# Last group's row tiles normalized one tile later, FFN units in another order, input loads moved in the queue

## The edit

In the last burst, tile `t - 1` is normalized in step `t`, after the sum of tile `t`; only tiles 0 to 3 are turned within the burst, and 4 to 7 are turned between the first FFN projections. The split of the weights of FFN block 1 (`gu_lo(1, 1)`) moves from step 2 of the burst to behind it. The first two FFN blocks run in the order (0, q 0), (1, q 0), (0, q 1), (1, q 1), for which `gu_at` gives the semaphore counts; ScalarE's and VectorE's programs are written out for blocks 0 to 3 accordingly, and `gu_hi(n)` waits for `fu_done` of `n * 2 - 1` instead of `n * 2 - 2`, for every block from 2 on. On the DMA queue the load of block `k + 3`'s input weights stands at the end of block `k`'s transfers instead of at the start of block `k + 1`'s, which differs at the first block and between groups. The first transposes of `dt` wait for one score tile less.

```diff
--- before.py
+++ after.py
@@ -203,6 +203,10 @@
 
             return c // 2, 4 * (c % 2)
 
+        def gu_at(n, q):
+
+            return q * 2 + n if isinstance(n, int) and n < 2 else n * 2 + q
+
         def chunk_order(final):
 
             return (0, 2, 1, 3, *range(4, 2 * TT)) if final else tuple(range(2 * TT))
@@ -284,19 +288,19 @@
             sp.wait_ge(cum_stored, 16 * 3 * NCH)
             load_cum(0, 0)
             load_cum(0, 1)
+            load_in(2, 1)
             store_g(6, 0)
             store_g(7, 1)
             for par in range(2):
                 sp.wait_ge(g_stored[par], 16 * NG // 2)
 
             def one(k, par, ahead=2):
+                load_out(k + 1, 1 - par)
+                for q in range(2):
+                    sp.wait_ge(exp_done, k * 8 + 4 * (q + 1))
+                    load_cum(k + 1, q)
                 if ahead >= 2:
-                    load_in(k + 2, 1 - par)
-                if ahead >= 1:
-                    load_out(k + 1, 1 - par)
-                    for q in range(2):
-                        sp.wait_ge(exp_done, k * 8 + 4 * (q + 1))
-                        load_cum(k + 1, q)
+                    load_in(k + 3, par)
 
             with group_loop(sp) as g:
                 with sp.Fori(0, GB // 2) as pair:
@@ -304,9 +308,11 @@
                         one(g * GB + pair * 2 + par, par)
                 sp.wait_ge(m_done, (g + 1) * (8 * GB) + 2)
                 sp.dma_start(g_sb[:, :, :], g_scratch[g + 1]).then_inc(g_in, 16)
-            with sp.Fori(0, GB // 2 - 1) as pair:
+            with sp.Fori(0, GB // 2 - 2) as pair:
                 for par in range(2):
                     one(pair * 2 + (par + (NG - 1) * GB), par)
+            one(NBLK - 4, 0)
+            one(NBLK - 3, 1, ahead=1)
             one(NBLK - 2, 0, ahead=1)
 
 
@@ -648,7 +654,7 @@
                         decay(g * GB + GB, 1)
                     if not final and t == 4:
                         decay(g * GB + GB, 2, heads=(0,))
-                    if final and t >= 2:
+                    if final and 2 <= t < 2 + TT // 2:
                         turned_hi(t - 2)
 
 
@@ -657,7 +663,7 @@
                 if isinstance(n, int) and n < 2:
                     act.wait_ge(ip_done, seq_of(NBLK + 9))
                 else:
-                    act.wait_ge(fu_done, n * 2 - 2)
+                    act.wait_ge(fu_done, n * 2 - 1)
                 act.copy(r(w_hi[:, par, :]), w_raw[:, par, 0:1024].bitcast(I32)).then_inc(f_hi, 1)
 
             def turned_hi(t):
@@ -700,18 +706,28 @@
                 act.copy(r(dst), src).then_inc(fd_hi, 1)
 
             def gate_out(n, q):
-                act.wait_ge(fg_done, n * 2 + (q + 1))
-                act.wait_ge(fh_done, n * 2 + (q + 1))
+                act.wait_ge(fg_done, gu_at(n, q) + 1)
+                act.wait_ge(fh_done, gu_at(n, q) + 1)
                 act.copy(xc[:, 0, :], ip[:, 0, :]).then_inc(fg_evac, 1)
 
+            turned_hi(TT // 2)
+            turned_hi(TT // 2 + 1)
+            gate_out(0, 0)
             turned_hi(TT - 2)
-            gate_out(0, 0)
             turned_hi(TT - 1)
+            gate_out(1, 0)
             act.wait_ge(out_done, NG * TT + 1)
             down_hi(0, 0, wo_hi[:, 0, :])
+            gate_out(0, 1)
             down_hi(1, 1, wo_hi[:, 1, :])
-            gate_out(0, 1)
-            with act.Fori(1, LATE // 2) as pair:
+            gu_hi(2, 0)
+            down_hi(2, 0, wo_hi[:, 2, :])
+            gate_out(1, 1)
+            gu_hi(3, 1)
+            gate_out(2, 0)
+            down_hi(3, 1, wo_hi[:, 3, :])
+            gate_out(2, 1)
+            with act.Fori(2, LATE // 2) as pair:
                 for par in range(2):
                     n = pair * 2 + par
                     gu_hi(n, par)
@@ -978,7 +994,6 @@
                         accumulate(t)
                         if t == 2:
                             gu_lo(0, 0)
-                            gu_lo(1, 1)
                     elif t % 2 == 0:
                         if t > 0:
                             accumulate(t - 1)
@@ -1005,11 +1020,12 @@
                     if not final and t == TT - 1:
                         accumulate(t)
                     if final:
+                        if t >= 1:
+                            normalize(t - 1)
                         dve.wait_ge(out_free, (NG - 1) * TT + (t + 3))
                         moments(t)
-                        if t >= 2:
+                        if 2 <= t < 2 + TT // 2:
                             turned_lo(t - 2)
-                        normalize(t)
 
 
             def moments(n):
@@ -1076,8 +1092,8 @@
                 dve.tensor_tensor(r(dst), src, hi, ALU.subtract).then_inc(fd_lo, 1)
 
             def times_up(n, q):
-                dve.wait_ge(fg_evac, n * 2 + (q + 2))
-                dve.wait_ge(fu_done, n * 2 + (q + 1))
+                dve.wait_ge(fg_evac, gu_at(n, q) + 2)
+                dve.wait_ge(fu_done, gu_at(n, q) + 1)
                 dve.scalar_tensor_tensor(h_sb[:, bass.ds(n, 1), q * HALF:(q + 1) * HALF], ip[:, 1, :].unsqueeze(1),
                                          fsc[:, 0, bass.ds(n, 1)], xc[:, 0, :].unsqueeze(1), ALU.mult,
                                          ALU.mult).then_inc(fh_done, 1)
@@ -1085,17 +1101,31 @@
 
             dve.wait_ge(c_in, 16 * 3)
             dve.tensor_tensor(fsc[:, 0, :], fsc[:, 0, :], fsc[:, 1, :], ALU.mult).then_inc(fsc_done, 1)
+            gu_lo(1, 1)
+            normalize(TT - 1)
+            turned_lo(TT // 2)
+            turned_lo(TT // 2 + 1)
+            dve.wait_ge(fsc_done, 1)
+            times_up(0, 0)
             turned_lo(TT - 2)
+            turned_lo(TT - 1)
             dve.wait_ge(dsc_in, 16)
             down_scaled(0, 0)
             down_scaled(1, 1)
-            turned_lo(TT - 1)
+            times_up(1, 0)
             down_lo(0, 0, wo_lo[:, 0, :], wo_hi[:, 0, :])
             down_lo(1, 1, wo_lo[:, 1, :], wo_hi[:, 1, :])
-            dve.wait_ge(fsc_done, 1)
-            times_up(0, 0)
             times_up(0, 1)
-            with dve.Fori(1, LATE // 2) as pair:
+            gu_lo(2, 0)
+            down_scaled(2, 0)
+            down_lo(2, 0, wo_lo[:, 2, :], wo_hi[:, 2, :])
+            times_up(1, 1)
+            gu_lo(3, 1)
+            down_scaled(3, 1)
+            times_up(2, 0)
+            down_lo(3, 1, wo_lo[:, 3, :], wo_hi[:, 3, :])
+            times_up(2, 1)
+            with dve.Fori(2, LATE // 2) as pair:
                 for par in range(2):
                     n = pair * 2 + par
                     gu_lo(n, par)
@@ -1227,8 +1257,8 @@
 
             pe.wait_ge(c_in, 16 * 3)
             pe.wait_ge(dt_ready, 2)
-            pe.wait_ge(g_evac, NG * BATCH)
             for q in range(2):
+                pe.wait_ge(g_evac, NG * BATCH - 1 + q)
                 for t in range(4):
                     last = pe.transpose(tr[:, q, t * P:(t + 1) * P], dt_l[:, (4 * q + t) * P:(4 * q + t + 1) * P], ident[:, :])
                 last.then_inc(tr_done, 1)
@@ -1340,7 +1370,7 @@
                     last.then_inc(yt_used if pos % 2 == 0 else out_done, 1)
                     if c % 2 == 1 and final and not early:
                         sum_rows(g, t, 1)
-                    if final and c % 2 == 1 and t >= 2:
+                    if final and c % 2 == 1 and 2 <= t < 2 + TT // 2:
                         turn_normed(t - 2)
 
             with group_loop(pe) as g:
@@ -1367,16 +1397,20 @@
             pe.wait_ge(xt_lo, TT // 2)
             pe.wait_ge(out_free, NG * TT + 1)
             project(0, 0, 0, ip[:, 0, :]).then_inc(fg_done, 1)
+            turn_normed(TT // 2)
+            turn_normed(TT // 2 + 1)
+            pe.wait_ge(out_free, NG * TT + 2)
+            project(0, 1, 0, ip[:, 1, :]).then_inc(fu_done, 1)
             turn_normed(TT - 2)
             turn_normed(TT - 1)
-            pe.wait_ge(out_free, NG * TT + 2)
-            project(0, 1, 0, ip[:, 1, :]).then_inc(fu_done, 1)
-            pe.wait_ge(xt_lo, TT)
-            pe.wait_ge(fg_evac, 2)
-            project(0, 0, 1, ip[:, 0, :]).then_inc(fg_done, 1)
-            pe.wait_ge(fh_done, 2)
-            project(0, 1, 1, ip[:, 1, :]).then_inc(fu_done, 1)
-            gate_up(1, 1)
+            pe.wait_ge(f_lo, 2)
+            for n, q in ((1, 0), (0, 1), (1, 1)):
+                if q == 1:
+                    pe.wait_ge(xt_lo, TT)
+                pe.wait_ge(fg_evac, gu_at(n, q) + 1)
+                project(n, 0, q, ip[:, 0, :]).then_inc(fg_done, 1)
+                pe.wait_ge(fh_done, gu_at(n, q) + 1)
+                project(n, 1, q, ip[:, 1, :]).then_inc(fu_done, 1)
             with pe.Fori(1, FB // 2) as pair:
                 for par in range(2):
                     gate_up(pair * 2 + par, par)
```

## What the kernel has to compute

```python
# attn: zxbcdt = x @ in_proj_w.T ; conv + silu ; scores with decay ; y = (Y_diag + Y_off) + D * x
y = y * silu(gate)
var = mean(yg * yg, axis=-1)                      # per group of 1024 channels, 8 groups
y = (yg * rsqrt(var + EPS)).reshape(b, l, DIN) * norm_w
attn = y @ out_proj_w.T
x = layernorm(x + attn)
# ffn: int32 weights with a scale for each row, I = 1376
g = einsum('bsh,ih->bsi', x, gate_w); u = einsum('bsh,ih->bsi', x, up_w)
x = layernorm(x + einsum('bsi,hi->bsh', g * u, down_w))
```

## Where the time went without the edit

| what | value |
| --- | --- |
| median of 3 runs | 1653.58 us (1651.65 to 1653.81) |
| the profiled execution: its time | 1651.11 us |
| the profiled execution: its span | 1649.3 us |
| TensorE (PE) busy | 1627.3 us, 99% of the span |
| VectorE (DVE) busy | 1274.0 us, 77% |
| ScalarE (ACT) busy | 977.0 us, 59% |
| GpSimd (POOL) busy | 495.3 us, 30% |
| DMA | 168.08 MB, mean 102 GB/s |
| share of the chain that ended last: PE, DVE | 93%, 3% |

### One profiled run, no edit

The page is one execution under the profiler, slowest core; times in us unless marked ns, Lnnn a source line. Parts: engine busy times, 40 slices in busy tenths (PEclk is TensorE's granted clock), DMA queues, the critical chain, the costliest instruction groups (busy, mean ns, idle before and its releaser), DMA issues.

```text
span 1649.3 us, 36160 instructions
## 1 busy us (share of the span) xinstructions
PE 1627.3 (99%) x10848; PEld 1296.6 (79%) x10848; DVE 1274.0 (77%) x1984; ACT 977.0 (59%) x1990; POOL 495.3 (30%) x434
## 2 busy tenths in 40 slices
PE   8999999999999999999999999999999999899998
PEld 6777878787877887788777877787778777678876
DVE  5877987788778877887788778878887788863344
ACT  6556775577557755775577457745774576422121
POOL 2363442234223422432243224312441243100000
PEclk9999999999999999999999999999999999999999
DMA  4246542255225422552254125512551253022101
GB/s 171 86 151 180 146 139 81 74 137 139 74 80 137 140 67 80 142 138 63 80 152 135 57 80 153 139 52 80 153 146 45 82 152 103 1 81 73 32 19 38
DMA packets 75695, 168.08 MB, mean 102 GB/s; under 512 B 15376, under 2 KB 18064, under 8 KB 75536
## 3 DMA queue, kind: packets, MB, share of 16 engines
q1 hardware_dynamic: 75664, 167.71, 35.6%
HBM read 157.70 MB, written 9.96 MB: 102 GB/s over the span
## 4 chain that ended last, share of the span: by engine, by line
PE 93%; DVE 3%; issue 1%; ACT 1%; DMA 1%; POOL 0%; SPq 0%; POOLq 0%; ACTq 0%; DVEq 0%
PE ip L1162 53%; PE ip L1338 21%; PE yp L1275 9%; PE ip L1398 3%; PE tr L1255 3%; PE yp L1162 2%; DVE xc L785 1%; PE yp L1310 1%; PE df L1211 0%; PE ip L1189 0%; DVE red L951 0%; PE tr L1211 0%; DVE m_sb L882 0%; DMA cum_i<-cum_scratch 0%; DMA acc<-hid_t 0%
## 5 line engine op out<-in xcount | busy, mean ns | idle before, releaser
L1162 PE MATMUL ip<-x_hi,w_hi 128*128 128x512 f32 x1264 | 512.7, 406 | 2.3 <-DVE xc L785 1.5
L1162 PE MATMUL ip<-x_lo,w_hi 128*128 128x512 f32 x1264 | 501.0, 396 | 0.0
L1162 PE MATMUL ip<-x_hi,w_lo 128*128 128x512 f32 x1264 | 500.5, 396 | 0.0
L574 ACT ACTIVATE df<-cum_i,neg_cum_j 128x256 f32<-128x256 f32 (+3 forms) x1024 | 354.2, 385 | 81.6 <-DVE m_sb L882 75.9
L785 DVE SCALAR_TENSOR_TENSOR xc<-ip,prm,xc 128x510 f32<-128x510 f32 (+2 forms) x432 | 321.7, 746 | 70.8 <-ACT xc L506 60.5
L1162 PEld LDWEIGHTS ip<-x_hi,w_hi 128*128 128x128 f32 x1264 | 238.0, 188 | 67.2 <-issue 11.5
L1162 PEld LDWEIGHTS ip<-x_hi,w_lo 128*128 128x128 f32 x1264 | 238.0, 188 | 57.7
L1162 PEld LDWEIGHTS ip<-x_lo,w_hi 128*128 128x128 f32 x1264 | 238.3, 189 | 52.1
L882 DVE SCALAR_TENSOR_TENSOR m_sb<-df,g_sb 128x320 f32<-128x320 f32 x512 | 242.1, 484 | 39.5 <-ACT df L574 29.3
L364 POOL TENSOR_TENSOR w_lo<-w_raw,w_hi 128x1024 fp32r<-128x1024 f32 x71 | 156.2, 2200 | 368.4 <-ACT w_hi L485 368.4
L440 POOL TENSOR_TENSOR work<-work 128x512 f32 (+1 forms) x128 | 162.8, 1294 | 177.3 <-DVE work L889 177.1
(11 more groups left out here) (119 smaller groups left out, 1900.5 us busy)
## 6 DMA issues: line engine op xcount, KB each, us to landing
cum_i<-cum_scratch SPq DMA_DIRECT2D x512, 160.0 KB, 3.0
w_raw<-in_pack SPq DMA_DIRECT2D x64, 514.5 KB, 4.1
wo_raw<-out_pack SPq DMA_DIRECT2D x64, 257.0 KB, 2.7
w_raw<-gu_pack SPq DMA_DIRECT2D x11, 512.0 KB, 3.6
g_scratch<-work SPq DMA_DIRECT2D x8, 640.0 KB, 3.2
g_sb<-g_scratch SPq DMA_DIRECT2D x8, 640.0 KB, 4.8
w_raw<-bc_pack SPq DMA_DIRECT2D x8, 517.0 KB, 4.1
wo_raw<-down_pack SPq DMA_DIRECT2D x11, 256.0 KB, 2.6
```

Source lines behind the costliest of these rows:

```text
L574: last = act.activation(df[:, u % 2, cols], cum_i[:, q, h, half, cols], ACT.Exp, bias=neg_cum_j[:, 4 * q + c, head])
L1162: last = pe.matmul(bank, r(w[:, par, at:at + P]), r(x), start=(n == 0), stop=(n == 3 * KC - 1))
```

## A guess before measuring

The prediction took TensorE, busy 99% of the span, to bound the kernel. It summed 1653.6 - 4.2 (last burst) + 13.6 (eight FFN stalls) = 1663.0 us, range 1657 to 1668, slower 0.91.

## Measured

New time over old: 1.0067, so slower.

The changed kernel takes 1664.41 us (median of 6 runs, 1663.39 to 1664.63) against 1653.53 us for the kernel before (6 runs, 1651.65 to 1653.81): ratio 1.0067, 95% interval 1.0054 to 1.008. It is slower by 10.9 us. The profiled executions' spans are 1662.8 and 1649.3 us, 13.5 us apart; their own times, 1664.63 and 1651.11 us, stand at the upper end of the one set of runs and the lower end of the other.

The account below looks back on a forecast made before the run.

Parts of the forecast that it names:

- The place of the wait: ScalarE, blocks n = 3 to 10: TensorE can't start half 1's gate until a 1.05 us cast and 0.59 us copy finish.
- under TensorE's next projection, at no cost: FFN: VectorE's split and product follow within 3 us, under TensorE's next projection of 2.8 us.
- The eight stalls: FFN gate and up projections: if the eight stalls lower the clock, the time nears 1670 us.
- The price of a wait: FFN blocks n = 3 to 10: about 1.7 us of idle TensorE each, 8 x 1.7 = 13.6 us, all on the chain.
- The gain in the burst: Last group's tiles: 1.1 us from the first wait, 1.5 to 2 from the second, 1 to 1.7 from the clock; some 4.2 us.
- TensorE's first wait for yt_lo: Last burst, 3.24 us wait: normalizing a tile later removes 0.68 us of waiting and a 0.55 us operation; 1.1 us expected.
- The second: Last burst, 2.27 us wait for yt_lo: the moved split (half of 2.35 us) shortens it; 1.5 to 2 us expected.
- The clock: Last burst: mean granted clock was 0.66 in the four us from 1428 on; 1 to 1.7 us of gain expected.
- The moved input loads: DMA queue: TensorE is busy 99% of the span with only short waits, so moved loads can hardly pay.
- The way to no loss: FFN: the copy's real wait isn't behind the cast, the eight stalls vanish, time 1649 us; faster 0.05, same 0.04.

## Afterwards

### Why the prediction of a slower kernel was right, and what it sized wrongly

**Main cause.** The loss comes from one number: ScalarE's cast of the weights of FFN block `n` waits until `n * 2 - 1` up projections are done (`fu_done`) instead of `n * 2 - 2`, and the cast stands ahead of the copy that TensorE needs for its next gate projection. Shown three ways: in the changed kernel TensorE waits 13.2 us in eight waits for that copy; with `n * 2 - 2` restored from block 3 on, and all else as changed, the time is 1647.94 instead of 1664.41 us; with `n * 2 - 1` put into the kernel before, and nothing else, it is 1669.6 us, where 21 runs of the kernel before have a median of 1653.1 us.

**The place of the wait.** The prediction said that TensorE, having finished an up projection of half 0, would have to sit through a 1.05 us cast and a 0.59 us copy for each of the blocks 3 to 10. There were eight waits of 1.62 to 1.67 us. It also said that the cast's place in ScalarE's program makes the wait. With the copy moved ahead of the cast the waits for it were gone, but the time fell only to 1656.62 us, since VectorE's product of gate and up projection then came 0.85 us late, behind VectorE's own split and scaling of weights. The prediction had put these under TensorE's next projection, at no cost, and in the changed kernel that held: in one block the product ended at 1486.30 us, and the projection that had started at 1484.32 us gave way to the next at 1487.2 us. The Trainium skill, page "PSUM — Partial Sum Buffer", section "Engine vs sequencer instructions", says that the queues of ScalarE, VectorE and GpSimd are strict first in, first out. The trace agrees: the copy started at 1483.69 us, 0.95 us after the cast, though the gate projection that it reads had been finished before the up projection of 2.8 us that the cast waited for. The eight stalls did not lower the clock, which the prediction had allowed for: the granted clock is 1.00 over all of the gate and up projections.

**The price of a wait.** This term was mis-sized: 8 x 1.7 = 13.6 us stood in the sum. The FFN's gate and up projections took 144.03 us in the changed kernel and 128.82 us with the shorter wait put back, so 15.2 us were measured, 1.90 us for each. The idle time that the profile shows (1.65 us) isn't all that a wait costs: the last matmul before the wait and the first behind it start 2.07 us apart where 0.235 is usual, and the next follows after 0.34 us, so some 1.9 us are lost from start to start. The forecast was 1663.0 us and the measured time 1664.4 us, and this term is 1.6 us too small. The medians of these two kernels are 16.5 us apart; their profiles have the other 1.6 us before the burst and behind the last sum, where the edit doesn't reach.

**The gain in the burst.** 4.2 us were expected. With the longer wait and the DMA order undone the kernel took 1649.56 us, 3.6 us less than the kernel before, and with the longer wait alone undone 1647.94 us, 5.2 us less. In the profiles of the kernel before and the changed one the burst fell from 55.77 to 51.46 us, and with the longer wait undone 0.23 us returned in the FFN. The parts came out as follows. TensorE's first wait for yt_lo fell from 3.24 to 2.01 us, by 1.23 us (1.1 expected), which is the 0.68 us of waiting for the inverse and the 0.55 us normalization that are no longer in front of it. The second fell from 2.27 to 0.98 us, by 1.29 us (1.5 to 2 expected): that is little more than the moved split of about 1.2 us. In the program one normalization went from behind to ahead of the sums of the same step, which would take back what else was gained, but no run separates the two. A new wait of 0.21 us came at a later tile. Some 0.4 us of the burst's 4.3 are only moved: five turned tiles stood before its last row sums and now four, and a turn takes 0.38 us from its start to that of the next product. The rest, some 1.6 us, is the clock.

**The clock.** 1 to 1.7 us were booked as a gain of the change, and its own profile has it in the burst: a clock of 1.00 where it was 0.66. But the step isn't sound. With the longer wait removed and the old DMA order, TensorE has the same idle times in the burst (2.01 us, then 0.97 us), and yet its matmuls start 0.43 us apart for a while after the first wait, where 0.235 us is usual, at a granted clock of 0.60 over four us, a stretch at the lower of the two levels, 1.2 GHz; that burst took 52.96 us instead of the 51.43 us that it took with the new DMA order. The kernel before lost its clock after the second wait, and the same burst in the kernel with only the longer wait lost it after the first (0.86 and 0.72 in the windows from 1414 and 1418 us). So shorter waits needn't keep the clock, and some 1.5 us of the burst's 4.3 is a gain that an execution may or may not have; that it came out in the changed kernel's profile was in part luck. The old burst lost its clock once in both of its profiles and the new one in one of four, too few to say how often either does. The Trainium skill, page "TensorE: Matmul & The Clock Gate", section "What's actually happening", says that the chip's view of TensorE's activity runs free of the kernel's start, so that the point of change differs from run to run; the profiles agree with that as far as they go, as each burst has two that differ (the fall after the first or after the second wait in the old one, a fall or none in the new one).

**The moved input loads.** They were said to be worth hardly anything, since TensorE has no wait in the main loop. From 250 to 1396 us it is busy 1145.98 of 1146 us before and 1145.97 after. The changed kernel came to its last burst 1.17 us later, but the same program without the longer wait came 0.03 us later, and the kernel before with only the longer wait 1.43 us later, with a program that is the same up to there: this is a difference between executions. Over the six profiles, arrival with the old DMA order was at 1396.91, 1398.34 and 1397.28 us and with the new one at 1398.08, 1396.94 and 1397.11 us. Of the changed kernel's 1.17 us, 0.35 us are there at 49 us into the run. The rest comes up between 126 and 186 us, at the start of the mixer's loop: there TensorE waits 2.35 us for VectorE (`work`) and then runs at a mean granted clock of 0.57 from 157 to 161 us, while in the kernel with the shorter wait put back, the same program up to there, the same wait is 0.79 us and the clock 1.00. Why that wait was longer this time is open. Without such a fall of the clock, two profiles with the new order went through the stretch from 126 to 161 us 0.84 and 0.75 us faster than the kernel before, 0.33 us of it at the first transposes of `dt` (a wait of 0.36 instead of 0.69 us); two others with the old order were 0.04 and 0.62 us slower than it. So the moved loads and the shorter wait for `dt` may gain a little there, which no median shows clear of the noise.

**The way to no loss** that was named, stalls that vanish since the copy's real wait isn't behind the cast, asked for 1649 us. That is close to the time of the kernel with the wait put back (1647.94 us), and no kernel with `n * 2 - 1` and the old order on ScalarE came near it.

**Open.** After the last sum the changed kernel takes 6.87 us to the end and the one before 5.67 us. The three other kernels with the new burst have 6.37 to 6.48 us, and the old one with the longer wait 5.72 us. The instructions up to the last store's issue are equally long, 3.21 us in both. What differs is the store: from issue to landing it takes 2.1 us in the kernel before and in the old one with the longer wait, 3.3 us in the changed kernel and 2.8 to 2.9 us in the other three. In the four with the new burst one packet on the queue for instructions (q14) falls into this time, in the other two none. Whether that packet delays the store, and why it is there, no run shows.

### What to carry to other kernels

When units of a pipeline change their order at its beginning only, the semaphore counts of the rest must stay as they were: here a wait that was one unit too long broke nothing and showed only as a new row of eight short, equal waits. Before moving a wait on one engine, look at what stands behind it in that engine's program, here a 0.59 us copy on which TensorE hung; a cast that another engine needs only a block later should not stand ahead of it unless its own wait is long over. Putting the copy in front won back 7.8 us here, the right count 16.5 us. And price a short stall of TensorE from start to start of its matmuls, as the restart adds some 0.2 us to the idle time shown.

### What was not expected of the hardware

- The clock was lowered for a few us after idle times of 2 to 3 us in some bursts and not in others with the same program for the burst: 0.60 over 1414 to 1418 us in one kernel and 1.00 in another, each after a wait of 2.01 us. It cost 52.96 - 51.43 = 1.5 us. The changed kernel lost its clock elsewhere, at 157 to 161 us (0.57), after a wait of 2.35 us. Eight or nine waits of 1.65 us, 13.1 us apart, never lowered it: the windows over the projections show 1.00.
- A wait of 1.65 us costs 1.90 us: the first matmul behind it is 0.34 us ahead of the second, where 0.235 is usual.
